# Earlier evictions of V, K and Q, and another order of TensorE's work between two query chunks

## The edit

The evictions of V, K and Q move one slot ahead, into the slot in which their last projection runs, on ACT and on DVE and in the queue of the stores. In TensorE's order the scores of pair 15 come ahead of the second layer's first tile, the product P.V of pair 14 follows them directly, the transposes of the maximum come behind the first tile of the second layer, and its broadcast comes ahead of the fourth tile. ACT copies the maximum ahead of the fourth GELU, and DVE reduces it ahead of adding the totals.

```diff
         V_AT = 2
-        V_OUT_AT = 6
+        V_OUT_AT = 5
         K_AT = {7: (0,), 8: (1, 2), 9: (3,)}
-        K_OUT_AT = 10
+        K_OUT_AT = 9
         Q_AT = {11: (0,), 12: (1, 2), 13: (3,)}
-        Q_OUT_AT = 14
+        Q_OUT_AT = 13
...
                 for p in range(PAIRS):
-                    if p == LAST and y:
-                        pe.wait_ge(xy_loaded[0], 16 * g)
-                        pe.wait_ge(a_lo_done, g)
-                        if project:
-                            pe.wait_ge(q_lo_done, n + 1)
-                        else:
-                            pe.wait_ge(y_saved, START + CT * (g - 1))
-                        layer2(0, g - 1, x_raw, y_ps[0])
...
                         scores(p, g + 1)
-                    if 0 < p and (p < LAST or not ahead):
+                    if p:
...
                 if not ahead:
                     values(LAST, g)
                 if y:
+                    pe.wait_ge(xy_loaded[0], 16 * g)
+                    pe.wait_ge(a_lo_done, g)
+                    if project:
+                        pe.wait_ge(q_lo_done, n + 1)
+                    else:
+                        pe.wait_ge(y_saved, START + CT * (g - 1))
+                    layer2(0, g - 1, x_raw, y_ps[0])
+                if ahead:
+                    max_transpose(g + 1)
+                if y:
                     pe.wait_ge(sums_done, TILES * (g + 1))
                     for c in (1, 2):
                         pe.wait_ge(xy_loaded[c], 16 * g)
                         layer2(c, g - 1, x_raw, y_ps[c])
                 if ahead:
-                    max_transpose(g + 1)
+                    max_broadcast(g + 1)
                 if y:
                     pe.wait_ge(xy_loaded[3], 16 * g)
                     pe.wait_ge(y_saved, START + CT * (g - 1) + 1)
                     layer2(3, g - 1, x_raw, y_ps[3])
-                if ahead:
-                    max_broadcast(g + 1)
                 sum_columns(g)
                 if ahead:
-                    if new_v is not None:
-                        pe.wait_ge(v_loaded[CHUNKS - 1], 48 * new_v)
-                    values(LAST - 1, g)
+                    values(LAST, g)
                 sum_broadcast(g)
-                if ahead:
-                    values(LAST, g)
...
                 if y:
-                    for c in range(CT):
+                    for c in range(CT - 1):
                         layer2(c, g - 1, x_raw, y_ps[c])
                 if ahead:
                     max_copy(g + 1)
+                if y:
+                    layer2(CT - 1, g - 1, x_raw, y_ps[CT - 1])
+                if ahead:
                     act.activation(warm[:, :], ones[:, :], ACT.Exp)
...
                 split_total(g)
-                total(g)
                 if ahead:
                     max_columns(g + 1)
+                total(g)
                 reciprocal(g)
                 normalise(g, first)
```

## The program it belongs to

```python
q = jnp.einsum('oc,bcn->bon', wq, xf) + bq[:, None]
k = jnp.einsum('oc,bcn->bon', wk, xf) + bk[:, None]
v = jnp.einsum('oc,bcn->bon', wv, xf) + bv[:, None]
attn = jax.nn.softmax(jnp.einsum('bci,bcj->bij', q, k), axis=-1)
out = jnp.einsum('bcj,bij->bci', v, attn)
x = jnp.einsum('oc,bcn->bon', wo, out) + bo[:, None] + x      # layer 0
return gelu(x + blockdiag(wc) applied to x)                   # layer 1, four groups of 128
```

## The kernel as it stood

| what | value |
|---|---|
| median of three runs | 2273.67 us (2269.52 to 2275.05) |
| profiled execution, its time | 2270.83 us |
| its span | 2269.0 us |
| granted clock of TensorE, mean | 0.989 of full speed |
| PE busy | 2134.5 us, 94% |
| ACT busy | 1801.4 us, 79% |
| POOL busy | 1726.8 us, 76% |
| DVE busy | 1718.1 us, 76% |
| chain that ended last, share of the span | PE 46%, POOL 30%, issue 12%, ACT 7%, DVE 4% |
| the copy of the maximum that opens a period (ACT L638), two in a row | starts at 1019.46 and 1088.03 us |

### Profiler output for the unedited kernel

One profiled execution on the slowest core, in us unless ns is written; L12 is line 12 of the kernel. 1 busy time (PEld: TensorE's weight loads), 2 busy tenths in 40 slices (PEclk: granted clock), 3 DMA queues, 4 the chain that ended last, 5 costly groups with the idle time before them and its releaser, 6 DMA issues.

```text
span 2269.0 us, 32364 instructions
## 1 busy us (share of the span) xinstructions
PE 2134.5 (94%) x9260; PEld 1584.2 (70%) x9260; DVE 1718.1 (76%) x2354; ACT 1801.4 (79%) x2653; POOL 1726.8 (76%) x967
## 2 busy tenths in 40 slices
PE   7988999999999999999998999999999999999987
PEld 6867767777667777677776777776777666666653
DVE  3377778777778777778777787777787888888874
ACT  3477878878878878788877788788888888888885
POOL 3377777977778877779876688777788788888885
PEclk9998999999999999999999999999999999999999
DMA  4111221222442221211434212212233311111110
GB/s 172 56 55 57 73 91 46 81 82 92 137 131 72 83 82 65 92 67 60 135 109 135 90 48 82 82 65 91 77 116 120 102 47 47 46 46 46 46 56 37
DMA packets 109827, 182.41 MB, mean 80 GB/s; under 512 B 12624, under 2 KB 32080, under 8 KB 109776
## 3 DMA queue, kind: packets, MB, share of 16 engines
q1 hardware_dynamic: 109776, 181.72, 23.9%
HBM read 108.27 MB, written 73.40 MB: 80 GB/s over the span
## 4 chain that ended last, share of the span: by engine, by line
PE 46%; POOL 30%; issue 12%; ACT 7%; DVE 4%; ACTq 0%; POOLq 0%; DMA 0%; DVEq 0%; SPq 0%
POOL s_sb L768 19%; PE s_ps L380 5%; PE s_ps L381 5%; PE s_ps L382 5%; PE pv_ps L418 4%; POOL nat_sum L756 3%; POOL s_sb L765 3%; PE w_ps L382 3%; PE w_ps L380 3%; PE pv_ps L380 3%; PE w_ps L381 3%; PE pv_ps L381 3%; PE pv_ps L382 3%; PE p_ps L423 2%; PE w_ps L423 2%
## 5 line engine op out<-in xcount | busy, mean ns | idle before, releaser
L768 POOL TENSOR_TENSOR s_sb<-s_sb,max_all 128x1024 f32<-128x1024 f32 x480 | 1149.7, 2417 | 0.0
L848 DVE TENSOR_TENSOR max_sb<-s_ps,max_sb 128x1024 f32<-128x1024 f32 x480 | 585.0, 1219 | 133.4 <-ACT s_sb L600 128.0
L600 ACT ACTIVATE s_sb<-s_ps 128x1024 f32<-128x1024 f32 x512 | 525.7, 1027 | 196.1 <-PE s_ps L382 151.7
L380 PE MATMUL s_ps<-q_hi,k_lo 128*128 128x512 f32 x1024 | 473.2, 462 | 21.5 <-DVE max_sb L845 8.0
L871 DVE TENSOR_TENSOR sum_sb<-p_ps,sum_sb 128x512 f32<-128x512 f32 x704 | 479.5, 681 | 0.0
L626 ACT ACTIVATE p_ps<-s_sb 128x512 f32<-128x512 f32 x768 | 436.2, 592 | 1.8 <-DVE sum_sb L871 1.6
L756 POOL TENSOR_TENSOR nat_sum<-odd_nat,nat_sum 128x512 f32<-128x512 f32 x224 | 294.2, 1313 | 164.8 <-ACT odd_nat L630 164.8
L863 DVE TENSOR_TENSOR even_lo<-p_ps,even_hi 128x512 fp32r<-128x512 f32 x512 | 350.9, 685 | 88.8 <-ACT p_ps L626 87.0
L381 PE MATMUL s_ps<-q_lo,k_hi 128*128 128x512 f32 x1024 | 405.1, 396 | 0.0
L382 PE MATMUL s_ps<-q_hi,k_hi 128*128 128x512 f32 x1024 | 404.9, 395 | 0.0
L765 POOL TENSOR_TENSOR s_sb<-s_sb,max_all 128x512 f32<-128x512 f32 x64 | 80.7, 1282 | 286.2 <-ACT max_all L638 286.2
(11 more groups left out here) (124 smaller groups left out, 3216.4 us busy)
## 6 DMA issues: line engine op xcount, KB each, us to landing
x_raw<-in_x_dram SPq DMA_DIRECT2D x220, 256.0 KB, 3.7
out_dram<-x_raw SPq DMA_DIRECT2D x124, 256.0 KB, 3.5
s_sb<-in_x_dram SPq DMA_DIRECT2D x9, 1024.0 KB, 8.0
q_hi_scratch<-stage_hi SPq DMA_DIRECT2D x31, 256.0 KB, 2.0
q_lo_scratch<-stage_lo SPq DMA_DIRECT2D x31, 256.0 KB, 2.3
q_hi<-q_hi_scratch SPq DMA_DIRECT2D x31, 256.0 KB, 3.2
q_lo<-q_lo_scratch SPq DMA_DIRECT2D x31, 256.0 KB, 3.5
k_hi_scratch<-stage_hi SPq DMA_DIRECT2D x24, 256.0 KB, 2.0
```

The costliest lines, as they stand in the source:

```text
L380: pe.matmul(o, a_lo, b_hi, start=start, stop=False)
L600: act.activation(s_sb[:, p, :, :], s_ps[:, p % 2, :, :], ACT.Copy).then_inc(s_saved, 1)
L768: pool.tensor_tensor(s_sb[:, p, :, :], s_sb[:, p, :, :], max_all[:, None, :].broadcast_to([P, 2, QC]), ALU.subtract)\
L848: dve.tensor_tensor(max_sb[:, :, :], s_ps[:, p % 2, :, :], max_sb[:, :, :], ALU.max)\
```

## On the chip

Change in run time: +1.7%.

The change makes the kernel slower: 2310.09 us, median of four runs (2308.71 to 2310.19), against 2271.6 us before, also a median of four; the ratio is 1.0168, 95% interval 1.015 to 1.0186. The profiled execution spans 2308.2 us against 2269.0.

The account below looks back on a forecast made before the run. TensorE was taken to bound the middle of the span; about +1.0 us in 23 projecting periods, and less in the others, made +15 to +25 us. Predicted 2290 us, range 2248 to 2312.

Parts of the forecast that it names:

- One wait would replace another: At the boundary, TensorE's 2.25 us wait for Q's low part goes; the maximum's transposes wait some 1.9 us instead.
- the old wait again: At the boundary, scores 15's wait of some 0.3 us and the transposes' 1.9 us together equal the removed 2.25 us.
- V's eviction, 0.9 us through DVE's order: In slot 5, V's eviction stands ahead of pair 5's maximum and ACT gives V late; scores 8 come about 0.9 us later.
- K was given 0.3: K's eviction, ahead of a maximum in the same way as V's, costs some 0.3 us.
- Q was given 0.3 for the scores behind it: Q's eviction stands ahead of pair 13's maximum in DVE's queue, so scores 15 wait some 0.3 us.
- Q's eviction in slot 13 was to take away the old wait: Ahead of the second layer's first tile, the change removes the 2.25 us wait 24 times, about 54 us if nothing replaced it.
- The late fourth GELU, up to 1 us at the start of a period: At a period's start, the later fourth GELU and table load cost up to 1 us, mostly hidden behind V's delay.
- The gain of 0.2 us from the earlier broadcast: At the boundary, the maximum's earlier broadcast gives 0.2 us.
- The sum for a projecting period, +1.0 us: All terms together add about 1.0 us in each of 23 projecting periods, less in the others: +15 to +25 us.
- The other side: DVE and ACT stay ahead of TensorE, 1.5 of 2.25 us kept in 24 periods, 2238 us; faster by over 0.3%: 0.27.

Follow-up runs that it names:

- the fastest version: Changed kernel with V and K evicted in slots 6 and 10, DVE's part of Q one slot later, second layer's second tile ahead of the transposes: 2192.96 us.

## Looking back

### Why the forecast was right in its direction and too small

The change made the kernel slower by 38.5 us (2310.09 against 2271.6), where the forecast had 15 to 25. The main cause is the earlier evictions: with V, K and Q evicted in their old slots and only the new order at the boundary left, the kernel took 2260.87 us. They cost in two ways, which against the kernel before come out about even. First, they stand ahead of running maxima in DVE's queue, and a period (the work on one chunk of queries) that projects takes 69.36 us at TensorE's full clock instead of 68.57. Second, behind the wait ahead of the maximum's transposes TensorE runs at 1.2 instead of 2.4 GHz for some 3 us in 14 of the 21 projecting periods counted, where before it fell so in 3; each such fall of the clock makes a period 1.66 us longer.

- **One wait would replace another: right as to the waits, wrong as to their price.** The forecast had the wait of 2.25 us for Q's low part go and one of 1.9 us come back ahead of the transposes; it measured 1.96 us. (The old wait was counted 24 times; the trace of before has it 23 times, 51.8 us, which changes nothing in the sum.) The step that failed is that this comes to "the old wait again": the forecast priced a wait by its length alone, and no term of its sum was for the clock. The falls beyond those of before add 18.4 us (14 x 1.66 - 3 x 1.6); that is the missing term. That it is the clock is shown by six matmuls of no use put into this wait in each projecting period: the kernel took 2284.45 us, 25.6 us less than the changed kernel without them, with no fall left.
- **V's eviction, 0.9 us through DVE's order: mechanism right, size twice too large on its own.** TensorE waits 0.66 us for the maximum behind it, and with V alone put back into slot 6 the full-clock period shortens by 0.48 us. K was given 0.3 and measured 0.30. Q was given 0.3 for the scores behind it, and measured 0.31. These three make 1.5 us in the forecast and 1.46 us when all three go back at once; that the sums meet is luck, since 0.37 of the 1.46 belongs to no single eviction.
- **Q's eviction in slot 13 was to take away the old wait: it isn't needed for that.** The new order at the boundary takes that wait off TensorE's path with Q still in slot 14, so the earlier slot only costs.
- **The late fourth GELU, up to 1 us at the start of a period: waits are there, their reason is open.** The first low part is waited for 0.2 us, and the first maximum 0.8 us where it was 0.3 before. In the fastest version, with that GELU early again but the maximum's broadcast and copy late again too, both waits were still there. The gain of 0.2 us from the earlier broadcast was too small, at least there: that step made the fastest version 45.6 us slower, though it can't be told how much of this is the broadcast's and how much the copy's.
- **The sum for a projecting period, +1.0 us: right at full clock, where it is +0.79.** It makes 16.6 us of 21 periods, which is the size that was forecast. The falls, 18.4 us more, were not in it.
- **The other side: wrong for this change, and near to what could be had.** The forecast gave 2238 us if DVE kept ahead of TensorE. It does not: the maximum comes 2 us late even with the evictions in their old slots. But the second layer's second tile put into that wait gave 2236.08 us, and with the evictions of V and K back and DVE's part of Q behind the maximum, 2192.96 us, 3.6% below the kernel before.

The new order at the boundary, alone, makes the kernel faster (2260.87 us, ratio 0.9927 to 0.9961), the earlier evictions alone make it slower (2300.58 us). The new order gains 0.67 us a full-clock period and has no wait for Q left in it that an earlier Q could take away. What V's earlier eviction costs depends on that order: TensorE waits 1.85 us for the maximum behind it in the old order, and 0.66 us in the new one.

### What to carry to other kernels

An eviction that is moved earlier in the queue of an engine that works in order holds up everything behind it for as long as its input is late; put it behind the results that the busiest engine waits for next, as one DVE instruction moved by one slot did here, for 37 us. A wait of TensorE that recurs in every period is to be priced by the clock behind it as well as by its length: look at the length of each period and the granted clock of the stretch behind the wait, not at the mean over the span, which moved only from 0.989 to 0.982 here. Where such a wait stands between pieces that may change places, put a piece whose inputs are ready into it.

### What the runs showed of the hardware

TensorE's clock can fall to half behind a wait of about 2 us, and the length of the wait alone does not decide whether it does. In the kernel after the change the wait of 2.0 us ahead of the transposes was followed by the half clock in 14 of 21 periods; with the evictions in their old slots and the same wait, in 4 of 21; and in 10 of 21 when that kernel's period was made longer by matmuls of no use elsewhere (69.13 us at full clock instead of 67.90). In the kernel before, a wait of 2.25 us was followed by it in 3 of 21. A wait of 1.7 us (DVE's part of Q one slot later) was followed by it in none of 21, and one of 0.6 us (the wait filled with matmuls of no use) in none. Each count is of one execution. Within the kernel after the change the wait is 1.96 us in a period with the fall and in one without. What does decide stays open. The Trainium skill, "TensorE: Matmul & The Clock Gate", Part 1, says that the chip's check of the engine's activity runs on its own time and does not start anew with the kernel. The counts of 4 and 10 of 21 with the same wait and two lengths of the period agree with that, but no run here shows the check itself.

What a fall costs is steady: 1.66 us in the kernel after the change (71.02 against 69.36 us), 1.64 us in the one made longer by matmuls (70.77 against 69.13) and 1.65 us with V put back (70.52 against 68.87). In the first of these the stretch of some 3.3 us behind the wait has a granted clock of 0.52.
